# Up product behind the first expert chunk, down product behind the turned attention output

### What does this kernel compute?

```python
x = x + xattn(layernorm(x), ctx)
# the feed-forward part, on layernorm(x) = xin:
x1 = xin + silu(conv(xin) @ pw_w.T + pw_b)
moe_out = combine(silu(x1 @ expert_w + expert_b), rw) @ out_w.T + out_b
h = norm_w * rms_normalised(x1 + moe_out)
ff = gelu(h @ ff_down_w.T + ff_down_b)          # "down" product
ff = ff @ ff_up_w.T + ff_up_b                   # "up" product
x = x + h + ff                                  # hx = h + x, then y = hx + ff
```

### Which lines change?

The down product of b - 3 now stands in the next body, between the transposes of the attention output and the query projection. The up product stands behind the first expert chunk and writes g_bank[1], once the rotary steps have read the query projection from there. The gelu and its high part move to the head of the next ScalarE body, and its low part to the head of the next GpSimd body. VectorE adds y from g_bank[1] between the first and the second maximum. The second expert chunk waits for the gelu instead of y, and the attention's output product, which also writes g_bank[1], waits for y.

```diff
--- before.py
+++ after.py
@@ -423,8 +423,12 @@
 
             def body(b, p):
                 o = 1 - p
-                Fr, M1, M2 = live(b + 1), live(b - 1), live(b - 2)
-                m1, m2, n = b - 1, b - 2, b + 1
+                Fr, M1, M2, M3 = live(b + 1), live(b - 1), live(b - 2), live(b - 3)
+                m1, m2, m3, n = b - 1, b - 2, b - 3, b + 1
+                if M3:
+                    wait(pool, "gl_hi_ready", m3 + 1)
+                    wait(pool, "up_mm", m3)
+                    g.tensor_tensor(gl_lo, gl, gl_hi.bitcast(F32), ALU.subtract).then_inc(S["gl_lo_ready"], 1)
                 if isinstance(b, int) and b == -1:
                     ln1_scale(0)
                     pool.wait_ge(S["ln1_rstd"], 1)
@@ -511,9 +515,6 @@
                     wait(pool, "h_ready", 2 * m2 + 2)
                     wait(pool, "y_ready", m2)
                     g.tensor_tensor(hx, h, x1[:, p], ALU.add).then_inc(S["hx_ready"], 1)
-                    wait(pool, "gl_hi_ready", m2 + 1)
-                    wait(pool, "up_mm", m2)
-                    g.tensor_tensor(gl_lo, gl, gl_hi.bitcast(F32), ALU.subtract).then_inc(S["gl_lo_ready"], 1)
 
             pipeline(pool, body)
 
@@ -556,10 +557,18 @@
 
             def body(b, p):
                 o = 1 - p
-                A, Fr, M1, M2 = live(b), live(b + 1), live(b - 1), live(b - 2)
-                m1, m2, n = b - 1, b - 2, b + 1
+                A, Fr, M1, M2, M3 = live(b), live(b + 1), live(b - 1), live(b - 2), live(b - 3)
+                m1, m2, m3, n = b - 1, b - 2, b - 3, b + 1
                 if isinstance(b, int) and b == -1:
                     first_hi(0)
+                if M3:
+                    act.preload_act_table(ACT.Gelu)
+                    wait(act, "dn_mm", m3 + 1)
+                    wait(act, "gl_lo_ready", m3)
+                    s.activation(gl, e_bank[1][:, 0:T], ACT.Gelu, bias=down_b[:, 0:1]).then_inc(S["gl_ready"], 1)
+                    wait(act, "gl_ready", m3 + 1)
+                    wait(act, "up_mm", m3)
+                    copy(gl_hi, gl, "gl_hi_ready")
                 if M2:
                     act.preload_act_table(ACT.Silu)
                 if M1:
@@ -696,14 +705,6 @@
                     wait(act, "pv_mm", 4 * b + 4)
                     wait(act, "oT_mm", 2 * b)
                     copy(o_sb[:, 1], g_bank[1], "o1_ready")
-                if M2:
-                    act.preload_act_table(ACT.Gelu)
-                    wait(act, "dn_mm", m2 + 1)
-                    wait(act, "gl_lo_ready", m2)
-                    s.activation(gl, e_bank[1][:, 0:T], ACT.Gelu, bias=down_b[:, 0:1]).then_inc(S["gl_ready"], 1)
-                    wait(act, "gl_ready", m2 + 1)
-                    wait(act, "up_mm", m2)
-                    copy(gl_hi, gl, "gl_hi_ready")
 
             pipeline(act, body)
 
@@ -855,13 +856,14 @@
                 if isinstance(b, int) and b == -1:
                     late_biases()
                     dve.wait_ge(S["small_in"], 80)
+                if A:
+                    maxima(b, 0)
                 if M3:
                     wait(dve, "up_mm", m3 + 1)
                     wait(dve, "hx_ready", m3 + 1)
                     wait(dve, "out_done", 16 * m3)
-                    v.tensor_tensor(flat(y), e_bank[1], flat(hx), ALU.add).then_inc(S["y_ready"], 1)
-                if A:
-                    maxima(b, 0)
+                    v.tensor_tensor(flat(y), g_bank[1], flat(hx), ALU.add).then_inc(S["y_ready"], 1)
+                if A:
                     maxima(b, 1)
                 if M1:
                     wait(dve, "att_mm", m1)
@@ -1075,7 +1077,7 @@
                         wait(pe, "rope_k_step", 3 * b + 6)
                         wait(pe, "v_ready", b + 2)
                 elif e == 1:
-                    wait(pe, "y_ready", m)
+                    wait(pe, "gl_ready", m)
                 else:
                     wait(pe, "ys_ready", CHUNKS * m + e - 1)
                 for k in range(NK):
@@ -1118,6 +1120,12 @@
                             last = t.transpose(sc[0][:, q * 512 + r * P:q * 512 + (r + 1) * P],
                                                o_sb[:, r // 2, (r % 2) * T + q * P:(r % 2) * T + (q + 1) * P], ident)
                         last.then_inc(S["oT_mm"], 1)
+                if M3:
+                    wait(pe, "hT_lo_ready", m3 + 1)
+                    for k in range(NK):
+                        last = mm3(e_bank[1][:, 0:T], w_k(w_hi, "down")[:, k], w_k(w_lo, "down")[:, k], hT_hi[:, k],
+                                   hT_lo[:, k], k == 0, k == NK - 1)
+                    last.then_inc(S["dn_mm"], 1)
                 if Fr:
                     wait(pe, "xT_lo_ready", n + 1)
                     wait(pe, "o1_ready", b)
@@ -1130,19 +1138,23 @@
                             last = mm3(g_bank[1][:, half * T:(half + 1) * T], w_k(w_hi, "q")[:, k, at],
                                        w_k(w_lo, "q")[:, k, at], xT_hi[:, k], xT_lo[:, k], k == 0, k == NK - 1)
                     last.then_inc(S["q_mm"], 1)
+                if A:
+                    scores(b, p, 0)
+                if M2:
+                    experts(b, p, 0)
                 if M3:
+                    if Fr:
+                        wait(pe, "rope_q_step", 3 * n + 3)
+                    elif M2:
+                        wait(pe, "topi_ready", 2 * m2 + 2)
                     wait(pe, "gl_lo_ready", m3 + 1)
                     wait(pe, "gl_ready", m3 + 1)
                     for q in range(NT):
-                        at = e_bank[1][:, q * D:(q + 1) * D]
+                        at = g_bank[1][:, q * D:(q + 1) * D]
                         mm3(at, gl_hi[:, q * P:(q + 1) * P], gl_lo[:, q * P:(q + 1) * P], w(w_hi, "up"), w(w_lo, "up"),
                             True, False)
                         last = bias(at, B_UP, D)
                     last.then_inc(S["up_mm"], 1)
-                if A:
-                    scores(b, p, 0)
-                if M2:
-                    experts(b, p, 0)
                 if M1:
                     wait(pe, "on_ready", 2 * m1 + 2)
                     if Fr:
@@ -1159,6 +1171,8 @@
                     wait(pe, "onT_lo_ready", m1 + 1)
                     if Fr:
                         wait(pe, "rope_q_step", 3 * n + 3)
+                    if M3:
+                        wait(pe, "y_ready", m3 + 1)
                     for q in range(NT):
                         last = token_major(g_bank[1][:, q * D:(q + 1) * D], onT_hi, onT_lo, "out", q)
                     last.then_inc(S["att_mm"], 1)
@@ -1258,12 +1272,6 @@
                     wait(pe, "xT_lo_ready", b + 2)
                     wait(pe, "o0_ready", b + 1)
                     transposes(g_bank[0], xn, "xT_mm")
-                if M2:
-                    wait(pe, "hT_lo_ready", m2 + 1)
-                    for k in range(NK):
-                        last = mm3(e_bank[1][:, 0:T], w_k(w_hi, "down")[:, k], w_k(w_lo, "down")[:, k], hT_hi[:, k],
-                                   hT_lo[:, k], k == 0, k == NK - 1)
-                    last.then_inc(S["dn_mm"], 1)
 
             pipeline(pe, body)
```

### What did one profiled run look like?

How to read it: one execution, slowest core, us unless ns; L and a number is a source line. 1 busy time by engine, 2 the same in 40 slices (tenths; PEclk the granted TensorE clock), 3 DMA queues, 4 the chain that set the end, 5 groups by cost and what they waited for, 6 DMA issues and landing times.

```text
span 792.3 us, 13844 instructions
## 1 busy us (share of the span) xinstructions
PE 682.3 (86%) x4195; PEld 474.2 (60%) x4226; DVE 534.1 (67%) x1124; ACT 456.8 (58%) x726; POOL 263.8 (33%) x437
## 2 busy tenths in 40 slices
PE   3367699999999999999999998999999998988684
PEld 2324356766657576656666575766566674756654
DVE  6394669686868767686868687776968684845331
ACT  1244465657575656666575757576665658475331
POOL 4451241525242342424152424324251524131301
PEclk9558599999999999999999999999999999999685
DMA  4841213131312222131313121221213030000000
GB/s 134 185 94 36 46 41 51 50 56 37 68 38 53 54 38 42 50 44 48 56 35 68 36 54 50 40 40 51 42 49 55 8 69 10 28 2 14 0 14 13
DMA packets 48802, 37.63 MB, mean 47 GB/s; under 512 B 7840, under 2 KB 39744, under 8 KB 48640
## 3 DMA queue, kind: packets, MB, share of 16 engines
q1 hardware_dynamic: 47408, 36.56, 21.7%
q10 hardware_dynamic: 1360, 0.66, 0.5%
HBM read 16.98 MB, written 4.21 MB: 27 GB/s over the span
## 4 chain that ended last, share of the span: by engine, by line
PE 30%; issue 23%; DVE 21%; POOL 11%; DMA 6%; ACT 5%; SPq 2%; DVEq 1%; POOLq 1%; ACTq 0%
DVE mx L753 8%; PE e L995 5%; DMA q_stack<-mT 4%; PE e L997 4%; PE e L996 4%; DVE work L769 3%; PE sc L1047 3%; ACT work L542 3%; DVE work L907 3%; PE g L1062 3%; POOL work L513 2%; POOL hot L504 2%; PE sc L1030 2%; PE e L1229 2%; PE g L995 2%
## 5 line engine op out<-in xcount | busy, mean ns | idle before, releaser
L753 DVE TENSOR_REDUCE mx<-sc 128x4 f32<-128x1024 f32 x128 | 151.8, 1220 | 13.9 <-PE sc L1030 13.7
L542 ACT ACTIVATE work<-sc 128x1024 f32<-128x1024 f32 x128 | 123.7, 1021 | 8.2 <-PE sc L1047 7.5
L535 ACT ACTIVATE work<-e 128x512 f32<-128x512 f32 x128 | 75.9, 594 | 89.6 <-PE e L1000 73.9
L995 PE MATMUL e<-w_hi,u_hi 128*128 128x512 f32 x256 | 112.4, 439 | 0.0
L769 DVE SCALAR_TENSOR_TENSOR work<-work,rw 128x256 f32<-128x256 f32 x224 | 92.9, 479 | 14.1 <-ACT work L535 7.8
L997 PE MATMUL e<-w_hi,u_lo 128*128 128x512 f32 x256 | 102.0, 399 | 0.0
L996 PE MATMUL e<-w_lo,u_hi 128*128 128x512 f32 x256 | 101.1, 395 | 0.0
L1047 PE MATMUL sc<-q_stack,k_stack 99*128 99x512 bf16 x256 | 71.1, 390 | 20.7 <-DMA q_stack<-mT 10.3
L1030 PE MATMUL sc<-k_stack,q_stack 97*128 97x256 bf16 x512 | 76.5, 284 | 9.3 <-DVE mx L753 8.0
L1062 PE MATMUL g<-work,v_aug 128*32 128x512 f32 x512 | 69.1, 612 | 3.2 <-ACT work L542 3.1
L1030 PEld LDWEIGHTS sc<-k_stack,q_stack 97*128 97x128 bf16 x512 | 49.4, 101 | 27.6 <-DVE mx L753 16.0
(11 more groups left out here) (180 smaller groups left out, 1626.8 us busy)
## 6 DMA issues: line engine op xcount, KB each, us to landing
q_stack<-qk_t SPq DMA_DIRECT2D x186, 64.0 KB
xin<-in_x_tok SPq DMA_DIRECT2D x16, 256.0 KB, 3.0
ctxin<-in_ctx_T SPq DMA_DIRECT2D x16, 256.0 KB, 3.2
xres<-in_x_tok SPq DMA_DIRECT2D x16, 256.0 KB, 3.9
out_y<-work SPq DMA_DIRECT2D x16, 256.0 KB, 2.0
k_stack<-qk_t SPq DMA_DIRECT2D x96, 32.0 KB
work<-in_w_experts SPq DMA_DIRECT2D x1, 2048.0 KB, 9.9
rope_q<-in_rope_q SPq DMA_DIRECT2D x1, 512.0 KB, 3.9
```

The lines of the kernel that those rows point to most:

```text
L535: s.activation(ys[:, e % 4].rearrange("p a d -> p (a d)"), e_bank[e % 2], ACT.Silu).then_inc(S["ys_ready"], 1)
L542: s.activation(probs[:, r % 2, 2 * (c % 2):2 * (c % 2) + 2].rearrange("p g n -> p (g n)"), sc[c % 2], ACT.Exp).then_inc(S["exp_ready"], 1)
L753: v.tensor_reduce(mx[:, q, R * g:R * g + R], sc[(c + 1) % 2].rearrange("p (r n) -> p r n", r=R), axis=AX.X, op=ALU.max).then_inc(S["max_re ...
L995: t.matmul(dst, l_hi, r_hi, start=start, stop=False)
```

### How fast was the old version?

| | before |
|---|---|
| median of three runs | 793.78 us |
| the profiled execution, its time | 794.15 us |
| the profiled execution, its span | 792.3 us |
| TensorE (PE) busy | 682.3 us, 86% |
| VectorE (DVE) busy | 534.1 us, 67% |
| ScalarE (ACT) busy | 456.8 us, 58% |
| GpSimd (POOL) busy | 263.8 us, 33% |
| chain that ended last: PE, issue, DVE, POOL | 30%, 23%, 21%, 11% |
| mean granted TensorE clock, share of full speed | 0.941 |

### Did it help?

Change in run time: -0.78%.

The kernel with the change takes 787.56 us, the median of 8 runs (784.57 to 792.62), against 793.67 us for the kernel before (8 runs, 791.68 to 797.74). The ratio is 0.9922, with a 95% interval of 0.9897 to 0.9947: about 6 us, or 0.8%, faster. The profiled execution has a span of 787.4 us, 4.9 us under the span before.

The account below looks back on a forecast made before the run. The prediction took TensorE's order up to the second scores to bound the full bodies. Plus 2 to 4 us there and minus 1 to 2 us in the last bodies gave about plus 2 us net: 796 us, range 789 to 802.

Parts of the forecast that it names:

- the term for the last bodies: In the last bodies, without attention, an expert chunk covers the up product's longer wait in one or two: minus 1 to 2 us.
- The term for the full bodies: In each of some 13 full bodies TensorE reaches the second scores 0.15 to 0.33 us later: plus 2 to 4 us.
- 0.80 us for the moved down product: Per full body, the down product, now in front of the second scores, adds 0.80 us from its first matmul.
- a wait of 0.37 us: Per full body, the up product's wait for the low part of the gelu, 0.37 us, is removed.
- a filled hole: Before the attention output's transposes, which the down product's old place partly filled; they come 0.1 to 0.28 us earlier.
- TensorE's order up to the second half of the scores: Mid-kernel, TensorE runs nearly without a hole, and its order sets when the second maximum can start.
- The strongest way to the other side: All 10.8 us of waits vanish, slack absorbs the down product's shift: about 785 us; chance of over 0.5% faster 0.18.

### Why was the prediction wrong?

The prediction was 796 us, with a small loss in the full bodies (those with all stages) and a small gain at the end. The measured time is 787.56 us, a gain of 0.8%, outside its range of 789 to 802.

**The main cause.** The gain lies in bodies 15 to 17, which have no query projection. There the up product, standing ahead of the scores and the first expert chunk, held TensorE while ScalarE and GpSimd made the gelu (1.49 us idle in body 15, 1.50 in body 16, 1.81 in body 17). Behind the first expert chunk it waits 0.24 us in body 16 and not at all in the other two. With the new order in the last four bodies alone the kernel took 787.19 us, the whole gain; with the new order in all bodies but those it took 793.94 us, no gain (kernel before: 793.30 us). It is the up product's move that does it: with it alone moved the three waits are gone but for 0.18 us in body 16, with the down product alone moved they stay, at 1.82 us each.

**The step that failed: the term for the last bodies.** The prediction took these to be the bodies without attention, and said that an expert chunk can cover the longer wait there "in one or two bodies, minus 1 to 2 us". The mechanism was right and the size was not: it is three bodies, and by the traces they gave 1.36, 0.99 and 2.45 us, 4.80 of the 4.9 us of span. What counts is the missing query projection: body 15 still has its attention, and its wait was as long as that of body 16. The trace of before held the size: the three waits add up to 4.80 of the 10.8 us that the up product waited in all. That the gains add up to the same is chance. In bodies 15 and 16 the moved down product took part of the gain back (with the up product alone moved they gave 1.70 and 1.50 us). In body 17 more was gained than the idle 1.81 us, for the stretch at 1.2 GHz there lasted 9.4 us before and 6.1 us after, and the second expert chunk, partly in it, took 2.28 and then 1.52 us.

**The term for the full bodies was also mis-sized.** The prediction gave each of some 13 full bodies (12 have an up product) 0.15 to 0.33 us more, from 0.80 us for the moved down product, less a wait of 0.37 us, less 0.1 to 0.28 us of a filled hole ahead of the transposes of the attention output. The first and the last of these held: 0.80 us, and the hole gave 0.18 us. The wait was too small: 0.37 us is counted from the modelled end of the last matmul, but the next matmul could have started before that end. By the starts, the way from the query projection to the product behind it went from 2.02 to 1.42 us, 0.60 us less; of this 0.52 us is the wait (with the up product alone moved that way took 1.50 us), and the rest comes from standing right behind the down product. So the sum is about zero, and a body takes 43.45 us after and 43.44 us before.

**What held.** TensorE's order up to the second half of the scores sets the length of a full body, as the prediction argued. The two halves of the change show it, for each moves the length by its own amount: with the up product alone moved a body took 42.79 us and the kernel 778.75 us; with the down product alone moved a body took 44.20 us and the kernel 805.38 us. In the full bodies the change is a gain of 0.65 us (43.44 to 42.79) and a loss of about the same size (42.79 to 43.45). The strongest way to the other side that the prediction named, all 10.8 us of waits gone and the down product's shift absorbed (785 us), came nearer to the measured time than its sum, but by luck: 9.0 us of waits went, and the shift was not absorbed.

**The gelu chain.** The table load on it took 1.28 us (669.82 to 671.10 in body 15 after, and the same length before). The Trainium skill, "ScalarE: Activation LUTs", section "What ACT_TABLE_LOAD costs", gives about 1283 ns for the load, and the trace agrees. The Trainium skill adds there a drain of about 1380 ns for every switch to a different set; it isn't seen here: in body 15 before the change the gelu started at 671.06, 0.02 us behind the end of the load (669.76 to 671.04).

### What carries over to other kernels?

Put work that needs nothing of a long chain between the chain and its consumer, and look for the gain first where the pipeline drains: there the work that covers the chain in the steady state is missing. Change one place at a time: here the two moves cancel in the full bodies, and one of them alone is worth 14.6 us instead of 6. Price a wait of TensorE by starts, as the distance from the first matmul of the group before to the first one behind, against the same distance without the wait. Before a term is given to "the last bodies", go through them one by one: which work does each still have, and how long is its own wait in the trace?

### What did the runs show that was not expected?

The idle time that the profile puts ahead of a matmul understates here what the wait costs. In a full body 0.37 us were shown, and 0.52 us came back by the starts. In body 15 1.49 us were shown; before, the up product came 2.52 us behind the first of the transposes ahead of it (670.31 to 672.83), and after, the next product came 0.82 us behind them (669.90 to 670.72), 1.70 us less.

The time that TensorE spends at 1.2 GHz near the end is not fixed by the order alone. Two kernels with the same order in body 16 were granted 1.00 and 0.84 of the full clock in the same ten microseconds of it, and their spans were 783.3 and 787.4 us, while their medians were 787.19 and 787.56 us. The eight executions of the kernel after lie between 784.57 us (mean granted clock 0.950) and 792.62 us (0.939). What decides it was not tried and stays open, so a difference of a few microseconds at the end of two traces is not by itself an effect of the change.
